# Additive attention: which engine adds the query to the keys, for four of 32 steps

**Profile.** The page is one execution under the profiler, slowest core; times in us unless marked ns, Lnnn a source line. Parts: engine busy times, 40 slices in busy tenths (PEclk is TensorE's granted clock), DMA queues, the critical chain, the costliest instruction groups (busy, mean ns, idle before and its releaser), DMA issues. The chain is left out here.

```text
span 2483.7 us, 33753 instructions
## 1 busy us (share of the span) xinstructions
PE 1928.5 (78%) x11848; PEld 952.6 (38%) x11848; DVE 1802.0 (73%) x5001; ACT 1384.8 (56%) x1659; POOL 286.6 (12%) x334
## 2 busy tenths in 40 slices
PE   4899596897466689999999999999999867523943
PEld 2566354665322123333333333333333533313822
DVE  2776435565678899999999999999997577652523
ACT  0222221222035999999999999999999311101400
POOL 5000202000000000000000000000000000164363
PEclk8899798887587999999999999999999988656966
DMA  6100300000000100000000000000000000314521
GB/s 192 69 1 1 121 1 19 1 1 18 34 17 28 68 1 1 1 1 1 1 1 1 1 1 1 1 1 1 1 1 1 7 0 1 142 43 118 160 68 51
DMA packets 51295, 73.22 MB, mean 29 GB/s; under 512 B 8128, under 2 KB 36304, under 8 KB 50384
## 3 DMA queue, kind: packets, MB, share of 16 engines
q1 hardware_dynamic: 42128, 44.06, 5.2%
q0 software_dynamic: 8736, 23.10, 3.2%
q10 hardware_dynamic: 288, 4.19, 0.4%
HBM read 39.87 MB, written 23.07 MB: 25 GB/s over the span
## 5 line engine op out<-in xcount | busy, mean ns | idle before, releaser
L1632 ACT ACTIVATE KM<-KM 128x2048 f32<-128x2048 f32 x311 | 595.5, 1936 | 3.6 <-DVE KM L1482 3.6
L1482 DVE TENSOR_SCALAR KM<-big 128x512 f32<-128x512 f32 x1244 | 514.1, 481 | 24.1 <-PE bank L1759 16.6
L1759 PE MATMUL bank<-KM,w_a_wa 128*32 128x512 f32 x2736 | 370.5, 615 | 77.3 <-ACT KM L1632 60.4
L1632 ACT ACTIVATE aa_args<-aa_args 128x2048 f32<-128x2048 f32 x153 | 294.5, 1938 | 1.5 <-DVE aa_args L1482 1.5
L184 POOL TENSOR_TENSOR nrstd<-nrstd,minus_half 128x4 f32<-128x4 f32 (+1 forms) x84 | 86.3, 1046 | 1800.4 <-DVE nrstd L161 1800.2
L1732 PE MATMUL bank<-rf_wgu,XT 128*128 128x512 f32 x512 | 280.8, 634 | 1.2 <-DVE t512b L1541 1.2
L1482 DVE TENSOR_SCALAR aa_args<-big 128x512 f32<-128x512 f32 x612 | 254.0, 481 | 6.2 <-PE bank L1759 5.9
L1759 PE MATMUL bank<-aa_args,w_a_wa 128*32 128x512 f32 x1360 | 182.7, 610 | 37.5 <-ACT aa_args L1632 28.3
L1759 PEld LDWEIGHTS bank<-KM,w_a_wa 128*32 128x32 f32 x2736 | 54.4, 108 | 287.6 <-ACT KM L1632 190.1
L1732 PEld LDWEIGHTS bank<-rf_wgu,XT 128*128 128x128 f32 x512 | 77.4, 188 | 178.0 <-issue 173.7
L1537 DVE SCALAR_TENSOR_TENSOR ST<-ST,bank 128x256 f32<-128x256 f32 x256 | 106.6, 416 | 43.7 <-ACT ST L1622 43.7
(11 more groups left out here) (370 smaller groups left out, 3191.8 us busy)
## 6 DMA issues: line engine op xcount, KB each, us to landing
queues<-zeros SPq DMA_DIRECT2D x1, 8192.0 KB, 24.7
KM<-queues SPq DMA_DIRECT2D x32, 256.0 KB, 2.9
results<-KM POOLq DMA_DIRECT2D x32, 256.0 KB, 2.8
KM<-in_task_W ACTq DMA_DIRECT2D x2, 2048.0 KB
big<-XN SPq DMA_DIRECT2D x16, 256.0 KB, 2.7
w<-in_w SPq DMA_DIRECT2D x1, 4096.0 KB
big<-in_w_pairs SPq DMA_DIRECT2D x1, 4096.0 KB
big<-XT SPq DMA_DIRECT2D x8, 256.0 KB, 2.3
```

Source lines behind the costliest of these rows:

```text
L1482: last = nc.vector.tensor_scalar(ARG(n, step)[:, cc, :], KU[:, i * T:(i + 1) * T], q, None, ALU.add)
L1632: last = nc.scalar.activation(ARG(n, step), ARG(n, step), ACT.Tanh)
L1759: last = nc.tensor.matmul(m.bank[g][32 * cc:32 * cc + 32, :], w["a_wa"][:, 30 - 2 * k:62 - 2 * k], ARG(n, step)[:, cc, :], start=k == 0, s ...
```

**Starting point.**

| | before |
|---|---|
| median of 3 runs | 2491.24 us (2490.84 to 2492.93) |
| the profiled execution, and its span | 2485.41 us, 2483.7 us |
| PE, DVE, ACT, POOL busy over the span | 78%, 73%, 56%, 12% |
| DMA | 73.22 MB, 29 GB/s in the mean |

**Task.**

```python
h = h + _L2_attn_ref(_layernorm(h, axis=-1), L2_attn_Wx, L2_attn_Wt, L2_attn_bt, L2_attn_Wa, L2_attn_ba)

def _L2_attn_ref(x, Wx, Wt, bt, Wa, ba):      # x 8x512x128, Wx and Wt 128x64, Wa 64x1
    k = x @ Wx
    q = x @ Wt
    h = jnp.tanh(q[:, :, None, :] + k[:, None, :, :] + bt)
    e = jnp.exp(jnp.einsum('bijq,qo->bij', h, Wa) + ba[0])
    s = jnp.sum(e, axis=-1, keepdims=True)
    return jnp.einsum('bij,bjd->bid', e / (s + EPS), x)
```

**Modification.**

`BIASED` shrinks from steps 12, 22 and 23 to step 22. Steps 12 and 23 go back to VectorE's sum and one tanh of 128x2048. For steps 10 and 26 GpSimd makes the four sums in place of VectorE. They have a signal of their own, `arg_pool`, and the same condition on the buffer. GpSimd's norm work is placed among the steps in the order of the other engines.

```diff
-    BIASED = (12, 22, 23)
-    args_before = lambda step: step - sum(b < step for b in BIASED)
-    arg, th, used = sig("arg", CS - len(BIASED)), sig("th", CS), sig("used", CS)
+    BIASED, POOLED = (22,), (10, 26)
+    args_before = lambda step: step - sum(b < step for b in BIASED + POOLED)
+    arg, th, used = sig("arg", CS - len(BIASED + POOLED)), sig("th", CS), sig("used", CS)
+    arg_pool = sig("arg_pool", len(POOLED))
...
         def _(pool):
...
-            for i in range(PAIRS):
-                norm.gpsimd(pool, i)
-            for n in range(COUNT):
-                norm2.gpsimd(pool, n)
+            norm.gpsimd(pool, 0)
+            for n in range(COUNT + 1):
+                for step in range(CS):
+                    if n >= 1 and step == NORM:
+                        norm2.gpsimd(pool, n - 1)
+                    if n == 0 and step in PROJ:
+                        norm.gpsimd(pool, PROJ.index(step) + 1)
+                    if n < COUNT and step in POOLED:
+                        if n % NC_ == 0 and step == POOLED[0]:
+                            pool.wait_ge(kq_sb.sem, kq_sb.at(n // NC_, 2))
+                        if n * CS + step >= NBUF:
+                            pool.wait_ge(used.sem, used.at(n, step - NBUF + 1))
+                        for cc in range(CG):
+                            last = nc.gpsimd.tensor_scalar(ARG(n, step)[:, cc, :], KU[:, n // NC_ * T:(n // NC_ + 1) * T], query(n, step, cc), None, ALU.add)
+                        last.then_inc(arg_pool.sem, 1)
...
             def arguments(n, i, step):
-                if step in BIASED:
+                if step in BIASED + POOLED:
                     return
...
-                    act.wait_ge(arg.sem, arg.at(n, args_before(step) + 1))
+                    if step in POOLED:
+                        act.wait_ge(arg_pool.sem, arg_pool.at(n, POOLED.index(step) + 1))
+                    else:
+                        act.wait_ge(arg.sem, arg.at(n, args_before(step) + 1))
```

**Outcome.** The kernel now needs 0.89% more time.

The change makes the kernel slower. It takes 2513.09 us in the median (2510.59 to 2520.24, 7 runs) against 2491.62 us before (2486.62 to 2494.99, 8 runs): a ratio of 1.0089, with a 95% interval of 1.0076 to 1.0102. The profiled execution has a span of 2512.6 us, before 2483.7; these two lie 28.9 us apart, the medians 21.5.

A forecast was written before the change was run, and what follows sets the result against it. ScalarE bounds the stage; relieved of 1.28 us it allows 69.7, but VectorE, busy 69.4 with 3.2 lost, plus 0.8 of waits, needs 70.2 instead of 71.0; 16 iterations save about 13 us: 2478 us, 8 in 10 for 2464 to 2510.

The forecast's parts named there:

- ScalarE bounds the stage, so its 1.28 us come back in full: ScalarE, busy 69.69 of 71.00 us an iteration, gives back 1.28 us with two query-as-bias steps fewer, alone allowing 69.7 us.
- VectorE has as many sums as before: VectorE takes over two steps and hands over two, so its sums stay at 29 steps of 1.67 us, 48.4 us.
- GpSimd and VectorE hold each other up: Beside each GpSimd sum, VectorE seems held until it ends: one 0.42 us sum done in about 1.0, a loss of 0.58.
- The size of that term: GpSimd's one-input sum put at 0.9 us; eight of them, with 68% of VectorE's time in sums, cost VectorE 3.2 us.
- VectorE "needs 70.2" us: VectorE's iteration: busy 69.4 us after the loss, plus 0.8 us of waits left, so the iteration falls from 71.0 to 70.2.
- GpSimd has time: GpSimd, busy 1.14 us an iteration, starts its sums as soon as the buffer is free, five steps ahead.
- The way to the other side: GpSimd's sum costs 1.27 us like the two-input form; VectorE loses 5.2, needs about 72.2 an iteration; kernel 2510 us.

**Why the prediction was wrong.**

It forecast 2478 us, 0.5% faster, and the kernel takes 2513.09 us, 0.9% slower. The main cause: GpSimd's sums of 128x512 hold VectorE up by 2.5 us per iteration, and all of it falls on VectorE's way to the norm of the routing, a place in the loop where ScalarE has to wait for VectorE. With these sums shrunk to 8 columns and all else as in the change, the kernel takes 2477.26 us against 2487.44 before; with the full sums added to the kernel before, into a tile that nobody reads, it takes 2539.24 against the same 2487.44.

- **That ScalarE bounds the stage, so its 1.28 us come back in full.** Half true. ScalarE is busy 69.69 of 71.00 us, but it already waited 0.52 us where it copies the transposed norm of the routing, for VectorE by way of TensorE: the two engines came there nearly together. With GpSimd's sums shrunk, the iteration fell by 0.65 us, what one of the two steps gives ScalarE back, and that wait grew by 0.65. A busy share of 98% did not show that the other engine stood right behind.
- **That VectorE has as many sums as before.** Right: 184 instructions in an iteration, before and after.
- **That GpSimd and VectorE hold each other up.** Right, and it was the deciding term. The traces show the hold on GpSimd's side: its first sum in the stage was kept out until 20 VectorE sums in a row had ended, and took 7.66 us, where such a sum takes 1.56 undisturbed. The Trainium skill, "SBUF — State Buffer", section "Who interferes with whom", states that VectorE in its two-port mode and GpSimd take turns at one shared port pair, whole instructions at a time. The traces agree with this on GpSimd's side. They don't bear out the full length on the other side, nor the prediction's reading that VectorE is held until GpSimd's instruction ends: a VectorE sum of 0.48 us took 0.68 to 0.90 beside GpSimd sums of 1.98 us, and two or three could pass in that time.
- **The size of that term.** GpSimd's sum was put at 0.9 us, between a memset of 0.53 and the two-input form of 1.25; it takes 1.56 undisturbed and 1.7 to 1.9 in the mean. The page "GPSIMD Engine Reference" of the Trainium skill, section "4.1 Engine selection", calls one-input forms roughly line-rate on GpSimd; here the one-input sum with a query column as its scalar was slower than the two-input add of the same size (1.27 us), and the measurement decides. VectorE's loss was put at 3.2 us per iteration, 0.40 for each of GpSimd's eight sums, and was 2.5, or 0.31 for each. So the one size was too low and the other too high, and the loss itself was not underrated.
- **The step that failed: that VectorE "needs 70.2" us, its busy time over the iteration plus 0.8 us of waits.** In the kernel before VectorE was idle 4.75 us of 71.00, and this step lets the loss use up all but 0.8 of them, without a reason. Of its waits only one, of 1.01 us, lay on the way where the loss falls, from the first expert unit to the routing's norm; the others lie elsewhere and are of no use there. On that way VectorE's busy time grew by 2.49 us (49.18 to 51.67) and the way by 1.51 (50.86 to 52.37). VectorE is busy 68.71 us of the iteration after, less than the 69.4 forecast, and yet the iteration is 72.2, as VectorE still idles 3.5 us, 2.2 of them at the first expert unit, where it waits for ScalarE. ScalarE's wait at the norm grew from 0.5 to 3.0 us. That this place decides was shown by giving ScalarE one step of VectorE's more: ahead of the norm (step 12) the kernel took 2481.88 us, behind it (step 18) 2524.52.
- **TensorE's clock was left out of the sum.** While VectorE is late, TensorE idles too, 1.8 us, and in some iterations its granted clock falls behind that. From 1323 to 1328 us the mean granted clock was 0.66, and the score matmuls of one step took 1.81 us together where they take 1.06 at the full clock of 2.4 GHz (the lower level is 1.2 GHz). 72 us later, behind an idle of 1.78 us, it stayed at 1.00. Iterations with a lower mean clock, 0.95 to 0.98, take 72.5 to 73.8 us in place of 72.2. In the profile after, 13 iterations took 947.4 us, before 923.6. Of the 23.8 us more, 13 x 1.16 = 15.1 are the longer way of VectorE, and 8.7 the iterations above 72.2 us. With the sums into a tile that nobody reads the share of the clock is larger: 75.1 us an iteration in place of 72.6 to 72.9. This is the stretch with the lower clock after, by engine, and then TensorE in it:

```profile
1323.00:1328.00 5.00, 3.39 (x18) 0.56 (x18) 4.98 (x14) 3.46 (x3) 0.00 (x0) 0.66 0.00 0
```

```profile
1324.07 0.44 PE L1715 MATMUL bank<-w_ident,XN 128*128 128x128 f32 x2 [1.85 <-DVE XN L168]
1324.43 1.81 PE L1774 MATMUL bank<-KM,w_a_wa 128*32 128x512 f32 x8
```

- **That GpSimd has time.** True in the loop, where ScalarE never waited for it, but not in the first iteration, which took 5.9 us more: there GpSimd's first sum was kept out by VectorE's, and ScalarE waited 4.8 us for GpSimd. With sums of 8 columns at the same places the first iteration was 0.9 us longer than before, and with the full sums into an unused tile 6.8.

The way to the other side that the prediction named was the right one in kind, a costlier GpSimd sum, and its time of 2510 us came within 3 us. That is luck: it rests on 5.2 us of loss spread over an iteration, where 2.5 us in the wrong stretch and the clock behind it made the same.

**What to carry to other kernels.**

Before work is moved between engines, find the one place in the loop where they meet, and add up each engine's work on its way there, and the waits that it still has on it; an average over the loop hides who is late. Work given to GpSimd is not free for VectorE: here 8 instructions of 1.56 us or more on GpSimd took 2.5 us from VectorE in an iteration, and 3.5 to 4.0 where their results went into a tile that nobody reads. To price such a move, run the unchanged kernel with the moved work done beside it into an unused tile: it shows the conflict without the gain. It is not the price of the change itself: here it cost 51.8 us, and the change, which also relieves ScalarE, 21.5.

**What the runs showed of the hardware.**

- A GpSimd tensor_scalar of 128x512 float32, with its scalar read from a column, takes 1.56 to 1.60 us undisturbed; of 128x8, four took 1.16 us together at the least. The two-input add of 128x512 takes 1.27.
- GpSimd can be kept out for long: behind an unbroken run of VectorE's sums from SBUF to SBUF one such instruction took 7.66 us, and one of only 128x8 took 5.52. Beside three VectorE instructions that read PSUM and the start of a sum, one took 1.56.
- The granted clock of TensorE fell in some iterations and not in others, behind idle times of 1.85 and 1.78 us at the same place. What decides between them, these runs do not show.
